# A two-layer gated attention and routed-MLP kernel: routing arithmetic woven between row statistics, the last group routed before the MLP, and a new opening order

## The chip, the cores and the metric

The kernel runs on one core of a Trainium2 chip. The metric is the device time of one launch in microseconds (us); lower is better.

## The reference, cut to what matters

```python
for l in range(2):                       # two layers, x is 4096 rows of 128
    x = x + tanh(g_xattn[l]) * attention_l(layernorm(x), ctx, ctx)   # 64 sequences of 64 rows
    x = x + tanh(g_ffn[l]) * mlp_l(layernorm(x))
# mlp_0: logits = x @ centroids.T; e = argmax(logits); own layernorm, gain and bias per expert;
#        relu(xn @ w1[e].T + b1[e]) @ w2[e].T + b2[e], gated by sigmoid(logit of e)
# mlp_1: logits = x @ wg_red.T @ unit(wg).T; e = argmax; score = softmax(logits).max;
#        (gelu(x @ w1[e] + b1[e]) @ w2[e] + b2[e]) * score
```

There are eight experts. Every row goes through one of them.

## The kernel before, in words

The 4096 rows are 32 tiles of 128 rows, in 8 groups of 4 tiles. Each layer has an attention part and an MLP part.

**Attention.** It is a loop of 8 steps (`attention` of each engine), one group in a step. TensorE (PE) makes `scores` of the step's group with 8 gate columns beside them, `project_k` and `project_v` for the next group, some filler matmuls (`keep_warm`, which do no useful work), the transposes `turn_probs` and `turn_queries`, the `ranks` of the group before, and `weigh_values`. ScalarE (ACT) takes the exponential, evicts and normalises. VectorE (DVE) begins a step with the row maximum `nmx` (L824). Then it works on the group before: `stats_b` (mean and variance of its new rows), `route_pick` (logits, argmax, one-hot; each instruction waits for the last one's semaphore through `link`), `route_slot` (the row's place in the sorted array). It ends with `stats_a` of coming groups, `shift_a`, `route_columns`, and `residual` (L732, L737), which writes the step's new rows. In layer 1 `route_score` writes a further column of the group before that, right behind `nmx`. `route_columns` waits for `pow_b`.

**GpSimd (POOL)** runs one queue in order. In step i of the attention it does `pow_a` (inverse roots for groups whose `stats_a` came one step before), two row scatters of group i-2 (`scatter_rows`, L375; each waits for that group's slots and columns), `pow_b` of group i-1 (L364), and the other two scatters. `tail` does the rest. Scatters of MLP output tiles (`scatter_out`, L410) stand between the last group's row scatters.

**MLP.** The sorted rows are read back as 39 tiles of one expert each. The first 13 tiles need only the rows of groups 0 to 4; tile 13 and later need every row scatter. SyncE (SP) loads each tile's rows (`load_rows`, 12 buffers) and expert weights (`load_stage`, 8 buffers). `load_rows(12)` waits for the first output scatter. PE does `turn_rows`, `first_product` (L1145) and `second_product` (L1156), ACT the activation, DVE `make_hat`, `make_rT`, `make_out`. In the kernel before, the last group (number 7) is routed inside the MLP: DVE does its statistics, pick, slots, columns and score between the tiles of loop turns -2 to 5, and PE its `ranks` after turn 1.

The program of each engine is written out by hand; the order in the code is the order on the engine, and semaphores join the engines.

Of the kernel before, what the change touches and what calls it, by code (L numbers as in the profile page):

```python
# [12 lines left out]
P = 128  # L13
# [11 lines left out]
def build(nc, t, out):  # L25
# [22 lines left out]
    STATS = (((3, 4), (5,), (6,), (7,)), ((2, 3, 4), (5, 6), (7,)))  # L48
# [3 lines left out]
    assert D == P and S * 2 == P and GT * TILES == P and ST % CHUNK == 0 and BATCHES[EARLY][1] - (E - 1) == CHUNK  # L52
# [6 lines left out]
    with ExitStack() as ctx:  # L59
# [23 lines left out]
        wsq, nsq, rn, gt = sb("wsq", [P, E]), sb("nsq", [P, E]), sb("rn", [P, E]), sb("gt", [P, E])  # L83
# [9 lines left out]
        minus_half = sb("minus_half", [P, 2, E])  # L93
# [129 lines left out]
        def _(sp):  # L223
# [22 lines left out]
            def mlp(l):  # L246
# [64 lines left out]
        def _(pool):  # L311
# [9 lines left out]
            def pow_a(l, g):  # L321
                pool.wait_ge(s_stA, n(l, g))
                part = tiles_of(g)
                pool.tensor_tensor(rA[:, part], pinA[:, part], minus_half[:, 0, 0:GT], ALU.pow).then_inc(s_powA, 1)  # L324

            pow_a(0, 0)
            pool.memset(X[:, :, D:D + E], 0.0).then_inc(s_xz, 1)
            pow_a(0, 1)
# [3 lines left out]
            pool.wait_ge(s_nmax, 1)  # L332
            pool.tensor_tensor(rn[:, :], nsq[:, :], minus_half[:, 0, 0:E], ALU.pow).then_inc(s_rn, 1)
            pool.memset(prT[1][:, :, :], 0.0).then_inc(s_const, 1)
            pow_a(0, 2)
# [22 lines left out]
            pool.memset(taken_end[:, E + 1:E + 2], float(CHUNK)).then_inc(s_const, 1)  # L358

# [19 lines left out]
            def attention(l):  # L379
# [3 lines left out]
                for i in range(G):  # L383
                    for g in stats_in_step(l, i - 1):
                        if l == 0 or i > 1:
                            pow_a(l, g)
                    if (l, i) == (1, 0):
                        for g in stats_in_step(1, 0):
                            pow_a(1, g)
# [848 lines left out]
```

## Time and profile before

| | us |
|---|---|
| median of 3 runs (lowest, highest) | 332.31 (331.85, 336.99) |
| the profiled execution's own time | 330.91 |
| its span, first to last instruction | 328.8 |
| PE busy | 276.5 (84%) |
| DVE busy | 225.2 (68%) |
| ACT busy | 190.8 (58%) |
| POOL busy | 183.2 (56%) |

The span is the time between the first and the last instruction in the trace; the execution's own time is a little longer. Busy shares are means over stages that differ: in the attention loops DVE and POOL are the busiest, in the MLPs PE. The mean granted TensorE clock is 0.941 of full speed.

### The profile page before, as it was taken

To read this page: it belongs to the slowest core of one execution; us is meant where nothing else is said; L and a number is where in the kernel's file an instruction comes from. 1 tells how busy PE (TensorE), PEld (TensorE's weight loads), DVE (VectorE), ACT (ScalarE), POOL (GpSimd) and SP (SyncE) were. 2 spreads that over 40 slices of the span, in tenths; PEclk is the share of its full clock that TensorE was granted. 3 is DMA by queue.
4 is the path that set the end of the run, shared out by engine and by line. 5 is a ranking of instruction groups with operands and counts; after the bars stand their busy time and mean duration, and the time that the engine had idled before them with its cause. 6 is when DMAs were issued, how large, how long until landed. Compare 5 with 4: busy or idle time off the path is not lost.

```text
span 328.8 us, 8466 instructions
## 1 busy us (share of the span) xinstructions
PE 276.5 (84%) x2212; PEld 238.4 (72%) x2212; DVE 225.2 (68%) x1060; ACT 190.8 (58%) x603; POOL 183.2 (56%) x204
## 2 busy tenths in 40 slices
PE   7777778737997999999998877884597989999990
PEld 6665556526996999999965444552497989999990
DVE  4589997896873576766675988888765735555650
ACT  2566767832685788778227457763266545565550
POOL 2273788786574455545523267776574735354553
PEclk9799999985999999999999979999578999999997
DMA  7993011148687898982090001113868578987810
GB/s 204 348 430 158 30 46 36 47 154 265 168 235 216 237 266 254 260 250 88 11 254 4 0 20 37 47 47 122 260 168 233 167 187 263 247 251 217 267 30 0
DMA packets 39965, 53.64 MB, mean 163 GB/s; under 512 B 5707, under 2 KB 26321, under 8 KB 39664
## 3 DMA queue, kind: packets, MB, share of 16 engines
q1 hardware_dynamic: 35088, 43.78, 45.9%
q0 software_dynamic: 4544, 8.93, 7.7%
q10 hardware_dynamic: 288, 0.40, 0.5%
q8 instruction: 20, 0.33, 0.4%
q14 instruction: 25, 0.20, 0.2%
HBM read 42.84 MB, written 11.16 MB: 164 GB/s over the span
## 4 chain that ended last, share of the span: by engine, by line
PE 36%; DVE 19%; issue 12%; DMA 11%; POOL 11%; SPq 7%; ACT 2%; POOLq 1%; DVEq 0%; ACTq 0%
PE pO L1156 12%; PE bank L1145 12%; DMA rows<-sorted_rows 7%; POOL sorted_rows L375 6%; POOL ROW L364 3%; DVE ROW L737 3%; SPq L217 3%; DMA sorted_rows<-ROW,slot 2%; SPq L256 2%; PE bank L974 2%; SPq L272 2%; DVE bnA L637 2%; PE bank L1135 2%; PE bank L1077 2%; PE pO L1065 2%
## 5 line engine op out<-in xcount | busy, mean ns | idle before, releaser
L540 ACT ACTIVATE hT<-bank,stage 128x128 f32<-128x128 f32 x312 | 88.3, 368 | 40.1 <-PE bank L1145 39.9
L1145 PE MATMUL bank<-rT,stage 128*128 128x128 f32 x624 | 88.3, 288 | 0.5 <-DVE rT L873 0.3
L1156 PE MATMUL pO<-W,hT 128*128 x624 | 83.0, 278 | 2.6 <-ACT hT L540 2.6
L1145 PEld LDWEIGHTS bank<-rT,stage 128*128 128x128 f32 x624 | 80.7, 202 | 1.9 <-DVE rT L873 0.8
L375 POOL DMA_INDIRECT sorted_rows<-ROW,slot x64 | 63.5, 991 | 31.6 <-issue 17.4
L1156 PEld LDWEIGHTS pO<-W,hT 128*128 128x128 f32 x624 | 76.5, 194 | 3.0 <-issue 3.0
L410 POOL DMA_INDIRECT out_dram<-ob,rows x39 | 37.9, 973 | 35.6 <-DVE ob L892 28.9
L410 POOL DMA_INDIRECT x_rows<-ob,rows x39 | 37.9, 971 | 32.6 <-DVE ob L892 22.9
L859 DVE TENSOR_SCALAR hat<-rows 128x128 f32<-128x128 f32 x78 | 28.0, 361 | 37.4 <-DMA rows<-sorted_rows 36.9
L478 ACT ACTIVATE xn<-X,nmA,rA 128x128 f32<-128x128 f32 x64 | 26.3, 483 | 19.4 <-DVE nmA L647 19.3
L324 POOL TENSOR_TENSOR rA<-pinA,minus_half 128x4 f32<-128x4 f32 x16 | 16.4, 1026 | 26.5 <-DVE pinA L642 26.4
L548 ACT ACTIVATE x2b<-rows 128x128 f32<-128x128 f32 x39 | 19.4, 497 | 17.3 <-DVE ob L892 16.9
L1135 PE MATMUL bank<-ident,hat 128*128 128x128 f32 x78 | 22.7, 296 | 7.4 <-DVE hat L859 7.3
L364 POOL TENSOR_TENSOR ROW<-pinB,minus_half 128x8 f32<-128x8 f32 (+1 forms) x16 | 22.0, 1375 | 8.4 <-DVE pinB L668 8.2
L885 DVE TENSOR_TENSOR yb<-pO,stage 128x128 f32<-128x128 f32 x78 | 22.0, 282 | 4.4 <-PE pO L1156 4.1
L1065 PE MATMUL pO<-ctxT,ident 128*128 128x512 f32 x38 | 20.3, 649 | 4.4 <-DVE ROW L737 4.4
L1028 PE MATMUL pO<-V,prT 128*128 128x137 f32 x128 | 21.0, 311 | 2.1 <-ACT prT L521 2.1
L1016 PEld LDWEIGHTS bank<-ident,pr 128*64 128x64 f32 x64 | 6.9, 120 | 19.5 <-ACT xg L509 16.0
L873 DVE TENSOR_SCALAR rT<-bank,stage 128x128 f32<-128x128 f32 x39 | 15.9, 407 | 6.3 <-PE bank L1135 5.7
L1028 PEld LDWEIGHTS pO<-V,prT 128*128 128x128 f32 x128 | 17.8, 207 | 2.7 <-ACT prT L521 2.7
L1016 PE MATMUL bank<-ident,pr 128*64 128x128 f32 x64 | 11.0, 300 | 10.4 <-ACT xg L509 10.4
L508 ACT ACTIVATE pr<-bank,nmx 128x64 f32<-128x64 f32 x64 | 14.7, 312 | 7.3 <-DVE nmx L824 7.3
(164 smaller groups left out, 410.3 us busy)
## 6 DMA issues: line engine op xcount, KB each, us to landing
stage<-in_EX_dram SPq DMA_DIRECT2D x78, 323.0 KB, 3.7
rows<-sorted_rows SPq DMA_DIRECT2D x78, 72.0 KB, 3.2
W<-in_W_dram SPq DMA_DIRECT2D x2, 2048.0 KB, 13.5
X<-in_x_dram SPq DMA_DIRECT2D x8, 256.0 KB, 6.2
ctxT<-in_ctxT_dram SPq DMA_DIRECT2D x8, 256.0 KB, 6.5
X<-x_rows SPq DMA_DIRECT2D x8, 256.0 KB, 5.0
sorted_rows<-pad_rows SPq DMA_DIRECT2D x18, 72.0 KB, 8.8
sorted_rows<-ROW,slot POOLq DMA_INDIRECT x64, 2.4
```

Source lines behind the costliest of these rows:

```text
L364: pool.tensor_tensor(ROW[:, t0:t1, C0:C0 + both].rearrange("p t c -> p c t"), pinB[:, 0:both, t0:t1], minus_half[:, 0:both, 0:t1 - t0], AL ...
L375: pool.indirect_dma_start(sorted_rows[l], bass.IndirectOffsetOnAxis(ap=slot[:, tt:tt + 1], axis=0), ROW[:, tt, :], None, bounds_check=DUMM ...
L410: pool.indirect_dma_start((x2_rows, out_rows)[l], bass.IndirectOffsetOnAxis(ap=rows[s % NR][:, ID:ID + 1].bitcast(I32), axis=0), ob[s % NO ...
L478: ins = act.activation(xn[c % 2][:, j, :], X[:, tt, 0:D], ACT.Identity, bias=nmA[:, tt:tt + 1], scale=rA[:, tt:tt + 1])
L540: ins = act.activation(hT[s % 3][:, part], pH[s % 3][:, part], func, bias=stage[s % NS][:, F + c:F + c + 1])
L859: dve.tensor_scalar(hat[s % 3][:, :], r[:, 0:D], r[:, C1:C1 + 1], r[:, C0:C0 + 1], ALU.subtract, ALU.mult).then_inc(s_hat, 1)
L885: dve.tensor_tensor(yb[s % 2][:, :], pO[:, s % 2, 0:D], stage[s % NS][:, F + FC + 2:SW], ALU.add).then_inc(s_yb, 1)
L1028: ins = pe.matmul(pO[:, j // 2, (j % 2) * VW:(j % 2 + 1) * VW], prT[g % 2][:, j, :], v, start=True, stop=True)
L1065: pe.matmul(pO[:, k % 2, :], ident[:, :], ctxT[:, 0:W], start=True, stop=True)
L1135: pe.transpose(pX[s % 2][:, 0:P], hat[s % 3][:, :], ident[:, :]).then_inc(s_rt, 1)
L1145: ins = pe.matmul(pH[s % 3][:, part], stage[s % NS][:, part], rT[s % 3][:, :], start=True, stop=True)
L1156: ins = pe.matmul(pO[:, s % 2, 0:D], hT[s % 3][:, c * P:(c + 1) * P], W2[l][:, bass.ds(experts[l][s] * F + c * P, P)], start=c == 0, stop= ...
```

## The change

- **Pick woven into statistics.** `stats_b` is gone. Its four statistics and four aggregate instructions now stand between the instructions of `route_pick`, in turn. In layer 1 the score of the group before (three instructions of `route_score`) is in the same weave. `pinB`, which `pow_b` waits for, comes near its end.
- **Last group routed at the attention's end.** On DVE `route_pick` and `route_slot` of group 7 come before the MLP loop, `route_columns` in its first turn; `later_counts` and `later_table` in turns -2 and 0, the score in turn 1. PE does `load_experts` and `ranks` of group 7 before the first tile. On POOL the eight row scatters of groups 6 and 7 come before any output scatter. In layer 1, ACT does that group's exponential before the first Gelu.
- **Fillers.** `keep_warm` runs one count in steps 1 to 7 of both layers (layer 1 had two in steps 0 to 6, layer 0 one in steps 2 to 6), into another PSUM bank, and waits for the earlier copy of the probabilities instead of the new rows. Three fillers ahead of layer 1's first `turn_queries` are gone.
- **Opening.** DVE does the query weights of layer 0 first and the gate columns before the second statistics. POOL writes all its constants before the first `pow_a`. PE turns the rows before it projects the values. Layer 1's key weights, gate norm and statistics of groups 2 and 3 move behind the first scores; layer 1's gate columns and value bias go from DVE in step 0 to ACT and PE at the start of MLP 0 (`next_gate`).
- **POOL's roots.** `pow_a` can do two groups in one instruction of 8 columns: groups 3 and 4, and 6 and 7, in layer 0; 3 and 4, and 5 and 6, in layer 1.
- **SP** loads expert weights for tiles 8 to 11 between pairs of pad fills, and 12 behind them (8 and 9 came before the fills).

```diff
-    STATS = (((3, 4), (5,), (6,), (7,)), ((2, 3, 4), (5, 6), (7,)))
+    STATS = (((3, 4), (5,), (6, 7)), ((2, 3, 4), (5, 6), (7,)))
...
-                load_stage(NS)
-                load_stage(NS + 1)
                 sp.wait_ge(s_toti, l + 1)
                 for e in range(E):
                     fill_pad(e)
-                    if e % 2 and NS + 2 + e // 2 < CHUNK:
-                        load_stage(NS + 2 + e // 2)
+                    if e % 2:
+                        load_stage(NS + e // 2)
+                load_stage(CHUNK - 1)
...
+            def pow_a(l, g, count=1):
+                pool.wait_ge(s_stA, n(l, g + count - 1))
+                part = slice(g * GT, (g + count) * GT)
+                pool.tensor_tensor(rA[:, part], pinA[:, part], minus_half[:, 0, 0:count * GT], ALU.pow).then_inc(s_powA, count)
...
+            for g in range(3):
+                pow_a(0, g)
...
             def tail(l):
                 first = (G - 2) * GT
-                scatter_rows(l, first, first + 3)
+                scatter_rows(l, first, first + 2)
                 pow_b(l, NB - 1)
-                scatter_rows(l, first + 3, first + GT)
-                for s in range(3):
-                    scatter_out(l, s)
-                for k in range(GT):
-                    scatter_rows(l, first + GT + k, first + GT + k + 1)
-                    scatter_out(l, 3 + k)
+                scatter_rows(l, first + 2, first + 2 * GT)
...
@@ scalar
             def mlp(l):
+                if l == 0:
+                    next_gate()
+                if l == 1:
+                    columns(1, NB - 1)
...
-                    if s == 3:
-                        columns(l, NB - 1)
+                    if (l, s) == (0, 3):
+                        columns(0, NB - 1)
...
@@ vector
-            def route_pick(l, b):
+            def route_pick(l, b, scored=None):
...
                 root = mark(dve.tensor_tensor(rAi[:, sl], pinA[:, sl], rA[:, sl], ALU.mult))
+                if scored is not None:
+                    ss = slice(*BATCHES[scored])
+                    dve.wait_ge(s_cact, nb_(l, scored))
+                    sums = mark(dve.reduce_sum(gsum[:, ss], ge[:, ss, :], X_AXIS))
+                dve.wait_ge(s_x1, nb_(l, b))
+                part_stats(t0)
+                after(root)
+                done = mark(dve.tensor_tensor(lg[:, sl, :], xg[:, sl, :], rAi[:, sl].unsqueeze(2).to_broadcast(te), ALU.mult))
+                if scored is not None:
+                    after(sums)
+                    sums = mark(dve.reciprocal(grec[:, ss], gsum[:, ss]))
+                part_stats(t0 + 1)
+                after(done)
+                done = mark(dve.tensor_tensor(lg[:, sl, :], lg[:, sl, :], ROW[:, sl, OG:OG + E], ALU.add))
+                part_stats(t0 + 2)
+                after(done)
+                done = mark(dve.reduce_max(top[:, sl], lg[:, sl, :], X_AXIS))
+                if scored is not None:
+                    after(sums)
+                    dve.tensor_scalar(ROW[:, ss, C4], grec[:, ss], tanh_g[:, 3:4], None, ALU.mult).then_inc(s_cols, 1)
+                stats = mark(part_stats(t0 + 3))
...
@@ vector, first_groups
+                prep_query(0)
                 prep_center()
                 stats_a(0, 0)
-                prep_query(0)
+                gate_columns()
                 shift_a(0, 0)
                 stats_a(0, 1)
-                gate_columns(0)
-                value_bias(0)
+                value_bias()
                 shift_a(0, 1)
-                evict_v(0, 0)
                 prep_query(1)
                 gate_norm()
-                stats_a(0, 2)
-                gate_scale()
+                evict_v(0, 0)
...
@@ vector, mlp
+                route_pick(l, NB - 1, NB - 2 if l == 1 else None)
+                route_slot(l, NB - 1)
                 for i in range(-4, ST + 1):
...
+                    if i == -4:
+                        route_columns(l, NB - 1)
                     if i == -2:
+                        later_counts(l)
...
@@ tensor
             def keep_warm(count, l, g):
-                wait_group(pe, s_x1, l, g)
+                wait_group(pe, s_pTc, l, g)
                 for k in range(count):
-                    pe.matmul(pO[:, k % 2, :], ident[:, :], ctxT[:, 0:W], start=True, stop=True)
+                    pe.matmul(pP[:, :], ident[:, :], ctxT[:, 0:W], start=True, stop=True)
...
-                    fill_time(3)
                     turn_queries(1, 0)
...
-                    elif l == 1 and i < G - 1:
-                        keep_warm(2, l, i - 1)
-                    elif 1 < i < G - 1:
+                    if i >= 1:
                         keep_warm(1, l, i - 1)
...
             def mlp(l):
-                pe.wait_ge(s_w2[l], 16)
+                load_experts(l, 0, CHUNK)
                 pe.wait_ge(s_kc, n(l, G - 1))
                 pe.wait_ge(s_vc, n(l, G - 1))
+                if l == 0:
+                    prep_gate(1)
+                ranks(l, NB - 1)
+                if l == 0:
+                    prep_value(1)
+                pe.wait_ge(s_w2[l], 16)
```

## Rows read from the trace of the kernel before

**Rows 1.** Windows: us, then busy us (count) of PE, PEld, DVE, ACT, POOL; clock; DMA.
```profile
112.00:159.00 47.00, 47.00 (x422) 46.96 (x421) 30.46 (x98) 38.12 (x126) 24.43 (x26) 1.00 0.73 212
190.60:194.30 3.70, 3.66 (x7) 1.65 (x8) 3.36 (x21) 1.69 (x7) 1.63 (x2) 0.58 0.06 20
```

**Rows 2.** Timeline of the opening: start, duration, instruction, idle before and what ended it.
```profile
1.59 4.64 PE L1083 MATMUL pO<-ident 128*128 128x128 f32 x20 [1.59 <-POOL ident L315]
...
17.34 0.42 DVE L824 TENSOR_REDUCE nmx<-bank 128x4 f32<-128x256 f32 x1
...
24.35 0.41 DVE L824 TENSOR_REDUCE nmx<-bank 128x4 f32<-128x256 f32 x1
```

**Rows 3.** Timeline of POOL's queue and DVE's wait for it, attention of layer 0.
```profile
34.01 1.19 POOL L375 DMA_INDIRECT sorted_rows<-ROW,slot  x1 [2.45 <-issue]
...
40.68 1.07 POOL L324 TENSOR_TENSOR rA<-pinA,minus_half 128x4 f32<-128x4 f32 x1
...
48.44 1.07 POOL L324 TENSOR_TENSOR rA<-pinA,minus_half 128x4 f32<-128x4 f32 x1
...
53.73 0.17 DVE L709 TENSOR_TENSOR zz<-top,ROW 128x4 f32<-128x4 f32 x1 [1.47 <-POOL ROW L364]
...
65.84 1.70 POOL L364 TENSOR_TENSOR ROW<-pinB,minus_half 128x8 f32<-128x8 f32 x1
```

**Rows 4.** Timeline of the attention loop of layer 1, steps 2 and 4.
```profile
190.64 3.26 PE L1065 MATMUL pO<-ctxT,ident 128*128 128x512 f32 x4 [2.29 <-DVE ROW L737]
...
205.82 0.41 DVE L824 TENSOR_REDUCE nmx<-bank 128x4 f32<-128x256 f32 x1
...
206.57 0.29 DVE L724 TENSOR_SCALAR ROW<-grec,tanh_g 128x4 f32<-128x4 f32 x1
...
207.72 0.96 POOL L375 DMA_INDIRECT sorted_rows<-ROW,slot  x1 [0.86 <-DVE ROW L724]
...
209.97 1.05 POOL L364 TENSOR_TENSOR ROW<-pinB,minus_half 128x4 f32<-128x4 f32 x1
...
212.49 0.42 DVE L824 TENSOR_REDUCE nmx<-bank 128x4 f32<-128x256 f32 x1
```

**Rows 5.** Timeline where attention hands over to MLP, and of the MLPs' waits and ends.
```profile
76.13 1.16 DVE L737 SCALAR_TENSOR_TENSOR ROW<-pO,rden,X 128x136 f32<-128x136 f32 x4
...
78.64 2.08 PE L1145 MATMUL bank<-rT,stage 128*128 128x128 f32 x8 [0.29 <-DVE rT L873]
...
102.10 0.33 PE L1135 MATMUL bank<-ident,hat 128*128 128x128 f32 x1 [1.41 <-DVE hat L859]
...
156.22 2.95 PE L1156 MATMUL pO<-W,hT 128*128 x24
...
234.33 1.16 DVE L737 SCALAR_TENSOR_TENSOR ROW<-pO,rden,X 128x136 f32<-128x136 f32 x4
...
236.82 2.08 PE L1145 MATMUL bank<-rT,stage 128*128 128x128 f32 x8 [0.17 <-DVE rT L876]
...
252.57 2.02 PE L1156 MATMUL pO<-W,hT 128*128 x8 [2.01 <-ACT hT L540]
...
317.95 2.84 PE L1156 MATMUL pO<-W,hT 128*128 x24
```

**Rows 6.** Timeline of the opening of layer 1's attention.
```profile
169.33 1.65 ACT L478 ACTIVATE xn<-X,nmA,rA 128x128 f32<-128x128 f32 x4 [2.25 <-DVE nmA L647]
...
173.19 0.60 PE L982 MATMUL bank<-ident,xn 128*128 128x128 f32 x4
```

**Rows 7.** Timeline of one group's statistics and pick, layer 0, step 3.
```profile
40.09 0.86 DVE L652 BATCH_NORM_STATS2 bnB<-ROW 128x6 f32<-128x128 f32 x4
...
42.07 0.19 DVE L672 TENSOR_REDUCE top<-lg 128x4 f32<-128x32 f32 x1
...
42.29 0.19 DVE L673 TENSOR_TENSOR hit<-lg,top 128x32 f32<-128x32 f32 x1
...
43.19 0.23 DVE L683 TENSOR_REDUCE oh<-oh 128x8 bf16<-128x40 bf16 x1
```

More of the change, by code:

```diff
@@ L383, in attention @@
                 for i in range(G):
-                    for g in stats_in_step(l, i - 1):
-                        if l == 0 or i > 1:
-                            pow_a(l, g)
+                    made = stats_in_step(l, i - 1)
+                    if made and (l == 0 or i > 1):
+                        pow_a(l, made[0], len(made))
                     if (l, i) == (1, 0):
-                        for g in stats_in_step(1, 0):
-                            pow_a(1, g)
+                        pow_a(1, 2)
+                        pow_a(1, 3, 2)
                     if i >= 2:
@@ L417, in _ @@
                 tail(l)
-                for s in range(3 + GT, ST):
+                for s in range(ST):
                     scatter_out(l, s)
@@ L526, in attention @@
                         normalise(l, i + 2)
+                    if (l, i) == (0, 0):
+                        act.activation(half_g[:, :], tanh_g[:, 2:3], ACT.Copy, scale=0.5)
                     b = batch_after(i - 1)
@@ L648, in shift_a @@
                                          ).then_inc(s_nm, 1)
-            def stats_b(l, g):
-                for tt in range(g * GT, (g + 1) * GT):
-                    ins = dve.bn_stats(bnB[:, tt, :], ROW[:, tt, 0:D])
-                link(ins)
-                for tt in range(g * GT, (g + 1) * GT):
-                    ins = dve.bn_aggr(ROW[:, tt, C1:C1 + 2], bnB[:, tt, :])
-                return mark(ins)
-            def route_pick(l, b):
+            def route_pick(l, b, scored=None):
                 t0, t1 = BATCHES[b]
@@ L665, in route_pick @@
                 root = mark(dve.tensor_tensor(rAi[:, sl], pinA[:, sl], rA[:, sl], ALU.mult))
+                if scored is not None:
[19 more added lines that the diff above has]
+                stats = mark(part_stats(t0 + 3))
+                after(done)
+                done = mark(dve.tensor_tensor(hit[:, sl, :], lg[:, sl, :], top[:, sl].unsqueeze(2).to_broadcast(te), ALU.is_equal))
+                after(stats)
+                whole_stats(t0)
+                after(done)
+                done = mark(dve.tensor_tensor(hit[:, sl, :], hit[:, sl, :], of_e, ALU.mult))
+                whole_stats(t0 + 1)
+                after(done)
+                done = mark(dve.tensor_reduce(first[:, sl], hit[:, sl, :], X_AXIS, ALU.min))
+                whole_stats(t0 + 2)
+                stats = mark(whole_stats(t0 + 3))
+                after(done)
+                dve.tensor_tensor(oh[b][:, 1:, :], first[:, sl].unsqueeze(2).to_broadcast(te), of_e, ALU.is_equal
+                                  ).then_inc(s_oh, 1)
+                after(stats)
                 if l == 0:
@@ L825, in attention @@
                     b = batch_after(i - 1)
-                    if l == 1 and batch_after(i - 2) is not None:
-                        route_score(1, batch_after(i - 2))
-                    if i >= 1:
-                        dve.wait_ge(s_x1, n(l, i - 1))
-                        ready = stats_b(l, i - 1)
-                        if b is not None:
-                            after(ready)
-                            route_pick(l, b)
+                    if b is not None:
+                        route_pick(l, b, b - 1 if l == 1 and b >= 1 else None)
                     if (l, i) == (0, 0):
-                        gate_columns(1)
-                        value_bias(1)
+                        gate_floor()
+                        stats_a(0, 2)
+                        stats_a(0, 3)
+                        shift_a(0, 2)
                     if l == 0 and i + 1 < G:
```

140 lines of the change are left out of this document (64 added, 76 removed).

## The prediction

> **What bounds the kernel now.** I read the windows by stage first, then the timeline of each stage, then the waits.
>
> In the middle of MLP 0 TensorE is busy for 47.0 of 47.0 us [rows 1]. A tile is 17 matmuls (one turn, eight, eight), so 422 of them are 24.8 tiles, 1.895 us each; 39 tiles need 73.9 us. MLP 0 runs from 78.64 to 159.17 (156.22 + 2.95), 80.5 us, so it loses 6.6; MLP 1 from 236.82 to 320.79, 84.0 us, and loses 10.1 [rows 5]. Part is a start at the low clock (eight matmuls take 2.08); part is waits: for a row tile late from DRAM (1.41 at tile 12 of MLP 0), and in MLP 1 for ACT, which breaks off for group 7's exponential (2.01).
>
> In layer 0's attention POOL is the bound from 34.01 on. Between two `pow_a`, 40.68 and 48.44, it does one `pow_a`, four scatters and one `pow_b` without a gap, 7.76 us; DVE waits 1.47 us for its `pow_b` before the columns [rows 3]. Ahead of 34.01 the opening's order is the bound: the first row maximum comes at 17.34, the second at 24.35 [rows 2].
>
> In layer 1 a loop through two engines sets the step, 6.67 us from 205.82 to 212.49 [rows 4]: `nmx`; the score is written at 206.57 and done at 206.86 (1.04 after `nmx` began); POOL's first scatter at 207.72 (0.86 later); a second scatter and `pow_b` from 209.97 (2.25 later) to 211.02; then DVE's columns and `residual`, and `nmx` again 1.47 later. 1.04 + 0.86 + 2.25 + 1.05 + 1.47 = 6.67.
>
> **Opening, and attention of layer 0.** I replay the new order with the old durations. TensorE's warm-up ends at 6.23 [rows 2], and the weight products follow at once, since the query weights are ready before that. The first group's shift is at about 7.9, because the gate copies now stand ahead of it; normalising (1.65, as in [rows 6]) ends at 9.6, turning at 10.7, projecting values at 12.6, DVE's eviction at 13.4. That is the first `nmx`: -3.9. POOL's constants end at about 5, ahead of the first statistics (about 6), so moving them costs nothing; without that cover at most their 3.3. Step 0 takes in two statistics and the gate floor, and loses the gate columns and value bias: about 7.6 for 7.0. The second `nmx` is at 21.0, not 24.35. Step 1 has the woven pick (next part, -1.0, half of it lost to waits for `evict_v`): first scatter 30.05, not 34.01 (-3.95). Behind it POOL stays the bound. A root of 8 columns takes 1.70 against 1.07 for 4 [rows 3]: one merged `pow_a` inside the chain saves 2 x 1.07 + 0.17 of issue - 1.70 = 0.6. So `pow_b` of group 5 (65.84) comes 4.6 earlier. In the last step `weigh_values` ends last, not POOL; the pick ahead of it is 1.1 shorter: attention ends at 71.6, not 77.29 (-5.7).
>
> **The weave.** Linked instructions start 0.22 apart (42.07, 42.29), four unlinked statistics take 0.86; from the first statistic to the last pick instruction (40.09 to 43.42) is 3.33 us [rows 7]. Woven, a statistic (0.2) or aggregate (0.08) fills each link, and I get 2.3: -1.0. The sum goes by these rows. The Trainium skill, "VectorE: DVE Perf Modes", sections "The DRAIN you can't avoid" and "Rules for kernel authors", speaks against it: a semaphore between chained instructions is said to cost nothing extra, so that only their number counts; by it the weave would save nothing (third rival). The 0.22 against 0.2 for an instruction four times as long says otherwise here.
>
> **Hand-over of layer 0.** From the end of `residual` to the first product is 78.64 - 77.29 = 1.35 now [rows 5]. New: pick 2.4, `ranks` on TensorE and slots to 3.4, `make_hat`; then DVE waits in `route_columns` for `pow_b` of group 7, with hat 1 and rT 0 queued behind it, and TensorE behind those. POOL has two scatters of group 5 and two of group 6 first (from 69.7, 1.25 each) and then 1.70: 76.65. Columns, hat and rT take 1.0: first product 77.7, 6.05 after the attention. The saving shrinks to 0.95. The 13 expert loads at the MLP's start show in no row: I bound them by 0 and 13 x 0.29 = 3.8 (the wait ahead of tile 0's product [rows 5]); either end lies under these 6 us, taken at 0. The next layer's gate work on ACT (some 2 us) lies there too; both uncovered would cost 1 to 2.
>
> **MLP 0.** The eight row scatters no longer alternate with output scatters. But the last four wait for ACT's columns behind tile 3 (10.8 after the first product), the first output scatter for those (16.8), and `load_rows(12)` for that (19.7, landing about 22.9). It is needed by 20.4 (fp 11 at 21.1 less hat and rT): 2.9 are lost there, more than now; but the loads of tile 13 and later then follow at SP's pace (1.65 a tile) and are no longer late. First product to end: 73.9 + 1.6 (low clock) + 2.9 = 78.4 instead of 80.5. MLP 0 ends at 77.7 + 78.4 = 156.1: -3.1. SP's new order of fills and expert loads (0.9 an issue) ends before 96, ahead of that wait: nothing; 0.9 each if not.
>
> **Opening of layer 1.** Rows are normalised at 170.98 (169.33 + 1.65), but the turn comes at 173.19, behind three fillers [rows 6]. Without them it comes at once: -2.2. DVE is free by then; next late is the row maximum itself.
>
> **Attention of layer 1.** Step 0 has no fillers ahead of `turn_probs`: -0.6 (four matmuls; they take 3.26 at the low clock [rows 4], about half of that at full, and DVE's statistics hide a part). Step 1 is bound by DVE: weave, -1.0. From step 2 on the loop above holds. In the weave the score's last instruction stands behind three statistics and three pick instructions: counting 0.33 for `nmx`, 0.08, 0.11, 3 x 0.2, 3 x 0.1, 0.07, it starts 1.47 after `nmx` and ends at 1.70, not 1.04. Everything on POOL shifts by 0.66: 7.33 a step. The six steps from 190.5 (the fillers of step 2 start at 190.64) to the attention's end at 235.49 take 45.0 now [rows 4, 5], because some are longer for reasons that go: fillers at the low clock in step 2, DVE's serial work in the table's step. They become 6 x 7.33 + 0.1 = 44.1: -0.9. Sum: -2.5.
>
> **MLP 1.** Same hand-over: score of group 6 done 1.37 after `residual`, scatter 0.86 later, two of them 2.25, `pow_b` 1.05 to 5.53, columns, hat, rT: first product 6.3 after, for 1.33: +4.95. Of the 10.1 lost, the break of ACT and the low clock behind it (3.9) go, since the exponential now comes before the first Gelu; the wait for row tile 13 too. I keep 4.6 (low clock 2.65, the rest late rows): -5.5. Net -0.5.
>
> **Sum.** -3.1 - 2.2 - 2.5 - 0.5 = -8.3 on the profiled execution's 330.91: 322.6. It ran 0.4% under the median of 332.31, so on the median 324.0. A kernel with no change measures within about 2%, so 325.7 is the limit of "faster".
>
> **Rivals.**
> 1. The score is not later in the weave, and the layer-1 loop is bound by DVE: about 6.2 a step, 6 x 1.1 = 6.6 less, 317.4. For it: DVE's sum is that short. Against: POOL waits 0.86 for the score in every such step [rows 4].
> 2. The clock falls in layer 1. With half the fillers, TensorE does nothing between filler and `turn_probs` for about 2 us in each step. In step 1 of the kernel before it stood idle 2.29 us and then ran at 0.58 of full speed, near the 1.2 GHz level [rows 1, 4]; four fillers took 3.26. `weigh_values` at that clock takes 1.0 more and ends last: 0.3 to 0.7 a step, 2 to 4 in all: 326 to 328. The Trainium skill, "TensorE: Matmul & The Clock Gate", section "HAM oscillation — how this bites in real kernels", says that such a cost is paid again at each gap; the price above is from rows.
> 3. The weave saves nothing: +1.0 in step 1 of each layer and in the last of layer 0, +0.65 in each of six layer-1 loops and the last hand-over: 7.5, 331.5.
> 4. Slower: the hand-overs aren't won back. First products come 4.7 and 4.95 later behind the attention, and the output scatters wait behind all row scatters, so that `load_rows(12)` lands later than I think. From 20.4 us after the first product each us late is lost 1:1. At 26 instead of 22.9 in MLP 0 and under 20.4 in MLP 1 that is 3 and 5.6; with MLP 1's other waits as now (5.5): +14, 338. For it: 1.41 at this very tile [rows 5]. Against: SP's chain of fills, which held it then, is earlier.
>
> **Chances.** Forecast 0.47 (its own range 319 to 329), rival 1 0.14, rival 2 0.24, rival 3 0.08, rival 4 0.07. Faster by over 2%: 0.14 + 0.72 of the forecast's + a little of rival 2, 0.53. Slower by over 2% (over 339): part of rival 4, 0.05. Same: 0.42. The range 315.5 to 332 leaves out rival 4 and the edges.
>
> **What would show it.** First `nmx` near 13.4; first scatter near 30; attention 0 ending near 71.6, and first product 6 later, DVE's `zz` and `gd` waiting for `pow_b` there. Steps of 7.3 in layer 1 with the score done 1.7 after `nmx`, and the clock there at full. Fewer waits of `hat` for rows behind tile 13. Wrong if layer-1 steps come to 6.2 or 8, or if either MLP runs much longer than 78.4 from its first product.

## The result, and the profile after

The changed kernel takes 321.55 us (median of 4 runs, 319.65 to 322.05). The kernel before takes 334.51 in the same comparison (332.5 to 333.5 in those further down), and the ratio is 0.963, interval 0.952 to 0.974: 3.7% faster. Ratios are of means of fast executions; one slow one each of the kernel before (336.99) and of the root-first kernel further down (317.55) is in the medians and not in the ratios. The profiled execution of the changed kernel takes 319.65 with a span of 317.9; before it was 330.91 with 328.8, so 10.9 of span are gone where 8.3 were forecast.

The span falls into nine stretches, each read from the timeline between two instructions (us):

| stretch | before | forecast | after |
|---|---|---|---|
| start to first `nmx` | 17.34 | 13.4 | 11.91 |
| to the end of layer 0's last `residual` | 59.95 | 58.2 | 57.27 |
| to the first product of MLP 0 | 1.35 | 6.1 | 5.90 |
| to the end of MLP 0 | 80.53 | 78.4 | 79.65 |
| to the first `nmx` of layer 1 | 16.17 | 14.0 | 14.03 |
| to the end of layer 1's last `residual` | 60.15 | 57.7 | 57.27 |
| to the first product of MLP 1 | 1.33 | 6.3 | 6.23 |
| to the end of MLP 1 | 83.97 | 78.5 | 77.57 |
| to the end of the span | 8.01 | 8.0 | 8.07 |

The timeline of the kernel after, with the lines that answer to [rows 2 to 7]:

```profile
11.91 0.41 DVE L859 TENSOR_REDUCE nmx<-bank 128x4 f32<-128x256 f32 x1
...
19.12 0.41 DVE L859 TENSOR_REDUCE nmx<-bank 128x4 f32<-128x256 f32 x1
...
19.52 0.28 DVE L666 BATCH_NORM_STATS2 bnB<-ROW 128x6 f32<-128x128 f32 x1
...
21.56 0.22 DVE L718 TENSOR_REDUCE oh<-oh 128x8 bf16<-128x40 bf16 x1
...
27.78 1.19 POOL L373 DMA_INDIRECT sorted_rows<-ROW,slot  x1 [2.51 <-issue]
...
68.02 1.16 DVE L774 SCALAR_TENSOR_TENSOR ROW<-pO,rden,X 128x136 f32<-128x136 f32 x4
...
74.11 0.17 DVE L746 TENSOR_TENSOR zz<-top,ROW 128x4 f32<-128x4 f32 x1 [1.66 <-POOL ROW L362]
...
75.08 2.08 PE L1176 MATMUL bank<-rT,stage 128*128 128x128 f32 x8
...
97.12 0.33 PE L1164 MATMUL bank<-ident,hat 128*128 128x128 f32 x1 [1.57 <-DVE hat L893]
...
164.85 1.65 ACT L471 ACTIVATE xn<-X,nmA,rA 128x128 f32<-128x128 f32 x4 [2.21 <-DVE nmA L655]
...
166.56 0.66 PE L1010 MATMUL bank<-ident,xn 128*128 128x128 f32 x4 [0.21 <-ACT xn L471]
...
196.90 0.41 DVE L859 TENSOR_REDUCE nmx<-bank 128x4 f32<-128x256 f32 x1
...
198.34 0.22 DVE L693 TENSOR_SCALAR ROW<-grec,tanh_g 128x4 f32<-128x4 f32 x1
...
199.41 0.97 POOL L373 DMA_INDIRECT sorted_rows<-ROW,slot  x1 [1.44 <-DVE ROW L693]
...
201.68 1.06 POOL L362 TENSOR_TENSOR ROW<-pinB,minus_half 128x4 f32<-128x4 f32 x1
...
204.17 0.41 DVE L859 TENSOR_REDUCE nmx<-bank 128x4 f32<-128x256 f32 x1
```

Statistics and pick take 2.26 (19.52 to 21.78) where they took 3.33 [rows 7]. In layer 1 the loop closes as forecast: the score is done 1.66 after `nmx` (198.56), the scatter follows 0.85 later, the root 2.27 after that and 1.06 long, `nmx` 1.43 behind it: 7.27. In the hand-over DVE waits 1.66 for `pow_b`, with the first `rT` behind it. And tile 12 still waits for its rows, 1.57, as it did [rows 5].

One caution for all traces below: an MLP whose code is unchanged differs between executions. From the attention's end to the MLP's end, MLP 0 took 85.6 to 87.9 in three kernels with the same code there, and MLP 1 took 83.6 to 85.4 in four. Differences under 2.5 us in an MLP are read from medians, not from one trace.

### The profile page after: what moved, and what is told of

The parts are those of the page before. It is cut to its first block, busy times and chain, and to the rows that moved or that the text cites. A ratio compares the mean times of both kernels' runs of the same rounds, so it can differ in the third digit from the quotient of the medians.

```text
span 317.9 us, 8432 instructions
## 1 busy us (share of the span) xinstructions
PE 267.4 (84%) x2196; PEld 234.4 (74%) x2196; DVE 211.1 (66%) x1056; ACT 189.9 (60%) x606; POOL 181.7 (57%) x200
## 4 chain that ended last, share of the span: by engine, by line
PE 38%; DVE 18%; POOL 14%; issue 13%; DMA 8%; SPq 4%; ACT 3%; POOLq 1%; DVEq 0%; ACTq 0%
PE bank L1176 16%; PE pO L1187 15%; POOL sorted_rows L373 8%; POOL ROW L362 5%; DMA rows<-sorted_rows 4%; DVE ROW L774 3%; DVE bnA L645 3%; PE bank L1164 2%; DVE bnB L666 2%; DMA x_rows<-ob,rows 2%; SPq L217 2%; PE pO L1111 1%; DMA out_dram<-ob,rows 1%; DVE mvA L648 1%; SPq L256 1%
## 5 line engine op out<-in xcount | busy, mean ns | idle before, releaser
L1176 PE MATMUL bank<-rT,stage 128*128 128x128 f32 x624 | 87.2, 285 | 0.0
L1187 PE MATMUL pO<-W,hT 128*128 x624 | 82.0, 275 | 0.0
L1176 PEld LDWEIGHTS bank<-rT,stage 128*128 128x128 f32 x624 | 79.5, 200 | 1.3 <-DVE rT L907 0.7
L403 POOL DMA_INDIRECT x_rows<-ob,rows x39 | 37.9, 972 | 29.4 <-DVE ob L926 19.7
L893 DVE TENSOR_SCALAR hat<-rows 128x128 f32<-128x128 f32 x78 | 27.8, 356 | 37.0 <-DMA rows<-sorted_rows 35.6
L1044 PEld LDWEIGHTS bank<-ident,pr 128*64 128x64 f32 x64 | 6.0, 115 | 33.8 <-ACT xg L500 33.7
L323 POOL TENSOR_TENSOR rA<-pinA,minus_half 128x4 f32<-128x4 f32 (+1 forms) x12 | 14.8, 1232 | 24.5 <-DVE pinA L650 24.5
L1164 PE MATMUL bank<-ident,hat 128*128 128x128 f32 x78 | 22.9, 294 | 6.5 <-DVE hat L893 5.5
L1056 PE MATMUL pO<-V,prT 128*128 128x137 f32 x128 | 22.5, 326 | 2.6 <-ACT prT L512 2.5
L1056 PEld LDWEIGHTS pO<-V,prT 128*128 128x128 f32 x128 | 19.0, 220 | 3.9 <-ACT prT L512 3.6
L774 DVE SCALAR_TENSOR_TENSOR ROW<-pO,rden,X 128x136 f32<-128x136 f32 x64 | 18.5, 352 | 0.6
```

What stands on the lines that cost most here:

```text
L403: pool.indirect_dma_start((x2_rows, out_rows)[l], bass.IndirectOffsetOnAxis(ap=rows[s % NR][:, ID:ID + 1].bitcast(I32), axis=0), ob[s % NO ...
L774: ins = dve.scalar_tensor_tensor(ROW[:, tt, 0:D + E], pO4[:, j // 2, j % 2, 0:D + E], rden[:, tt:tt + 1], X[:, tt, :], ALU.mult, ALU.add)
L893: dve.tensor_scalar(hat[s % 3][:, :], r[:, 0:D], r[:, C1:C1 + 1], r[:, C0:C0 + 1], ALU.subtract, ALU.mult).then_inc(s_hat, 1)
L1056: ins = pe.matmul(pO[:, j // 2, (j % 2) * VW:(j % 2 + 1) * VW], prT[g % 2][:, j, :], v, start=True, stop=True)
L1164: pe.transpose(pX[s % 2][:, 0:P], hat[s % 3][:, :], ident[:, :]).then_inc(s_rt, 1)
L1176: ins = pe.matmul(pH[s % 3][:, part], stage[s % NS][:, part], rT[s % 3][:, :], start=True, stop=True)
```

## The experiments

All are edits of the changed kernel. The columns: median; a step of layer 1 (`nmx` of step 4 to step 5); from the attention's end to the MLP's end, layers 0 and 1; from SP's issue of the first row load to that of row tile 12, layers 0 and 1.

| kernel | us | step | MLP 0 | MLP 1 | rows 0 to 12 |
|---|---|---|---|---|---|
| before | 334.51 | 6.67 | 81.9 | 85.3 | 26.9, 28.4 |
| changed | 321.55 | 7.27 | 85.6 | 83.8 | 28.5, 27.8 |
| score ahead | 318.30 | 6.67 | 86.1 | 83.8 | 27.3, 27.4 |
| + unwoven | 323.73 | 6.68 | 85.7 | 84.2 | 30.9, 30.9 |
| old hand-over 0 | 321.77 | 7.26 | 88.1 | 83.9 | 28.3, 27.4 |
| no filler in layer 1 | 320.88 | 7.25 | 87.9 | 83.6 | 30.7, 27.1 |
| root first | 316.31 | 6.12 | 88.0 | 85.9 | 27.4, 26.7 |
| columns early | 319.48 | 7.26 | 85.5 | 85.4 | 27.0, 27.5 |
| fillers in hand-overs | 320.58 | 7.27 | 85.6 | 84.6 | 28.7, 27.2 |
| these three | 314.43 | 6.12 | 84.9 | 86.3 | 26.8, 26.7 |
| root first, columns early | 314.46 | 6.13 | 86.8 | 83.7 | 26.9, 27.0 |
| + half the fills on ACT | 310.32 | 6.08 | 82.9 | 84.8 | 23.8, 26.6 |
| + four more loads on SP | 320.78 | 6.14 | 90.4 | 87.2 | 30.7, 30.8 |
| + half the fills, fillers | 310.17 | 6.13 | 83.7 | 82.5 | 24.3, 25.4 |

In four kernels part of the layer-0 figure in the last column is SP's wait for the first output scatter: 2.0 in the changed one and in the one with fillers, 3.7 in the unwoven one, 3.4 in the one with no filler in layer 1.

### Is the loop of layer 1 closed through POOL and the score?

```diff
                 if scored is not None:
-                    ss = slice(*BATCHES[scored])
-                    dve.wait_ge(s_cact, nb_(l, scored))
-                    sums = mark(dve.reduce_sum(gsum[:, ss], ge[:, ss, :], X_AXIS))
+                    route_score(l, scored)
...
-                    sums = mark(dve.reciprocal(grec[:, ss], gsum[:, ss]))
...
-                    dve.tensor_scalar(ROW[:, ss, C4], grec[:, ss], tanh_g[:, 3:4], None, ALU.mult).then_inc(s_cols, 1)
```

> The changed kernel, except that in layer 1 the score (sum, reciprocal, product) of the group before is done in one piece ahead of the woven statistics and pick, not spread through them. Theory of the prediction (layer 1's step is a loop through POOL that begins when the score is done): the score is done 1.04 after the row maximum instead of 1.66, so steps 2 to 7 of layer 1 take 6.67 instead of 7.27 to 7.35 (6 x -0.62 = -3.7), and the hand-over to MLP 1 becomes shorter by 0.6; in all -4.3, 315.3 against the profiled 319.65. Rival (VectorE or the chain through TensorE and ACT sets the step): the pick ends 0.3 later, nothing is won, steps stay at 7.3 or become 0.3 longer: 319.6 to 321.5.

Measured: 318.30 (317.51 to 318.58), -3.3. The timeline of this kernel, one loop:

```profile
203.35 0.41 DVE L851 TENSOR_REDUCE nmx<-bank 128x4 f32<-128x256 f32 x1
...
204.18 0.24 DVE L753 TENSOR_SCALAR ROW<-grec,tanh_g 128x4 f32<-128x4 f32 x1
...
205.28 0.97 POOL L373 DMA_INDIRECT sorted_rows<-ROW,slot  x1 [0.85 <-DVE ROW L753]
...
207.54 1.06 POOL L362 TENSOR_TENSOR ROW<-pinB,minus_half 128x4 f32<-128x4 f32 x1
...
210.02 0.41 DVE L851 TENSOR_REDUCE nmx<-bank 128x4 f32<-128x256 f32 x1
```

The score is done 1.07 after `nmx`, and everything behind it comes 0.6 earlier: 6.67. Only two of the six steps reach 6.67; the others take 7.07, 6.83, 7.38 (where DVE makes the tile table) and 7.00, and three of these turn out to be held by DVE in the next run. So the loop as forecast is right, and the score's place in the weave cost 3.3.

### What is the weave itself worth?

```diff
-                part_stats(t0)
-                after(root)
-                done = mark(dve.tensor_tensor(lg[:, sl, :], xg[:, sl, :], rAi[:, sl].unsqueeze(2).to_broadcast(te), ALU.mult))
-                part_stats(t0 + 1)
-                after(done)
...
+                for tt in range(t0, t1):
+                    ins = part_stats(tt)
+                link(ins)
+                for tt in range(t0, t1):
+                    ins = whole_stats(tt)
+                link(ins)
...
+                link(dve.tensor_tensor(lg[:, sl, :], xg[:, sl, :], rAi[:, sl].unsqueeze(2).to_broadcast(te), ALU.mult))
...
```

> As the run before it (score ahead), and the weave is undone: four statistics, four aggregates, then the seven pick instructions, each linked to the one before, as in the kernel before; the order of everything else stays new. Theory: from the first statistic to the count behind the pick 3.3 instead of 2.3. Where POOL's loop sets the step (layer 1 from step 2 on) that lies in VectorE's slack and costs nothing: 6.67 a step as with the weave. It costs 1.0 in step 1 of each layer, about 1.1 at the end of layer 0's attention and 1.0 in the hand-over of each layer at most: +2 to +4 against the score-ahead kernel, so within 2 of the changed kernel. Rival 1 (the weave pays in every step): +1.0 in 14 steps, +10 or more against the score-ahead kernel. Rival 2 (a link costs no time of its own, only the number of instructions counts): the two kernels agree within 0.5.

Measured: 323.73 (322.37 to 324.51), +5.4 against the kernel with the score ahead. The same 18 instructions take 3.27 in a row:

```profile
19.64 0.86 DVE L666 BATCH_NORM_STATS2 bnB<-ROW 128x6 f32<-128x128 f32 x4
...
21.56 0.19 DVE L689 TENSOR_REDUCE top<-lg 128x4 f32<-128x32 f32 x1
21.78 0.19 DVE L690 TENSOR_TENSOR hit<-lg,top 128x32 f32<-128x32 f32 x1
...
22.68 0.23 DVE L700 TENSOR_REDUCE oh<-oh 128x8 bf16<-128x40 bf16 x1
```

Steps that POOL's loop holds don't change (6.67 and 6.68). The 5.4 lie in steps that DVE holds: 7.62 for 6.62, 8.92 for 7.99 and 8.02 for 6.94 in layer 0 (where one step is shorter, 7.57 for 8.17), 8.59 for 7.59, 7.84 for 7.07, 8.12 for 7.38, 7.71 for 7.00 in layer 1; in the two traces the attentions are 3.3 and 3.2 longer. There are more such steps than I expected (+2 to +4 in all). The second rival falls: linked instructions in a row start 0.22 apart (21.56, 21.78), and in the weave of the changed kernel two of them start no further apart with an aggregate between them (0.21 to 0.22), and 0.29 or 0.30 apart with a statistic:

```profile
20.60 0.17 DVE L696 TENSOR_TENSOR hit<-lg,top 128x32 f32<-128x32 f32 x1
20.72 0.18 DVE L669 BATCH_NORM_AGGREGATE ROW<-bnB 128x2 f32<-128x6 f32 x1
20.82 0.18 DVE L700 TENSOR_TENSOR hit<-hit,iota_e 128x32 f32<-128x32 f32 x1
```

The changed kernel, whose weave also holds the score, is only 2.2 faster by medians than this unwoven one, and the intervals of the two overlap (0.966 to 0.974 for the unwoven one): the score's place gives back 3.3 of the 5.4. The Trainium skill, "VectorE: DVE Perf Modes", section "Rules for kernel authors", advises to cut the number of chained instructions, not the semaphores; here the number of instructions stayed and 5.4 us hung on their order, so by the measurement the number alone does not decide.

### Does the early routing of the last group cost layer 0 anything?

```diff
-                route_pick(l, NB - 1, NB - 2 if l == 1 else None)
-                route_slot(l, NB - 1)
                 for i in range(-4, ST + 1):
...
+                    if i == 0 and old:
+                        route_pick(l, NB - 1, NB - 2 if l == 1 else None)
+                    if i == 2 and old:
+                        route_slot(l, NB - 1)
-                    if i == -4:
+                    if i == (3 if old else -4):
                         route_columns(l, NB - 1)
...
+                    if i == 1 and old:
+                        ranks(l, NB - 1)
```

> The changed kernel, except that in layer 0 the last group is picked, ranked and given its slots between the first tiles of the MLP, with the row scatters between the first output scatters, as in the kernel before; layer 1 stays changed. Theory: the first product comes 1.4 after the attention's end instead of 5.9, the MLP then takes 80.5 from its first product instead of 79.65, so that from the attention's end to the MLP's end it takes 81.9 instead of 85.55: -3.7, 316 against the profiled 319.65. Rival (the early routing is paid back inside the MLP): the MLP's waits for rows grow by as much as the hand-over shrinks, 319 to 321.

(`old` is layer 0; POOL's `tail` there is that of the kernel before.) Measured: 321.77 (320.90 to 325.12): no gain. The forecast of -3.7 falls. So the early routing of the last group brings layer 0 nothing either. The first product comes 3.37 after the attention, not 1.4, and DVE waits at three of the first tiles for their rows:

```profile
71.82 0.34 DVE L903 TENSOR_SCALAR hat<-rows 128x128 f32<-128x128 f32 x1
74.38 0.58 DVE L903 TENSOR_SCALAR hat<-rows 128x128 f32<-128x128 f32 x1 [2.22 <-DMA rows<-sorted_rows]
...
77.62 0.35 DVE L903 TENSOR_SCALAR hat<-rows 128x128 f32<-128x128 f32 x1 [1.35 <-DMA rows<-sorted_rows]
...
80.06 0.35 DVE L903 TENSOR_SCALAR hat<-rows 128x128 f32<-128x128 f32 x1 [1.77 <-DMA rows<-sorted_rows]
```

(This profiled execution began 2.4 later, first `nmx` at 14.31, ahead of anything that was edited.) The attention now ends so early that the row loads are not there. From its first product the MLP then takes 84.70, not 80.5: TensorE waits 1.12 for ACT, and 1.30, 1.19 and 0.81 around tiles 10 to 13. The 5.9 of the hand-over replace such waits; that is the rival's case, as far as one trace shows it.

### Does the clock in layer 1's loop matter?

```diff
-                        keep_warm(1, l, i - 1)
+                        keep_warm(0 if l == 1 else 1, l, i - 1)
```

> The changed kernel without TensorE's one filler matmul in each step of layer 1's attention. Theory (POOL's loop sets the step, TensorE has about 1.7 us of slack in it): the clock falls to its lower level in most of these steps, the probabilities times values take about 2.2 instead of 1.2, and the step stays at 7.3: within 1 us of the changed kernel (319 to 321). Rival (the clock sets the step): 0.3 to 0.7 more in each of seven steps, 2 to 5 in all, 322 to 325.

Measured: 320.88 (319.60 to 322.08), no difference. Windows of layer 1's loop (columns as in [rows 1]), the kernel after and then this one:

```profile
192.00:214.00 22.00, 17.09 (x134) 11.22 (x132) 14.56 (x100) 14.60 (x44) 15.14 (x16) 0.92 0.12 41
```

```profile
192.00:214.00 22.00, 15.37 (x125) 12.31 (x126) 14.57 (x99) 14.51 (x42) 16.17 (x17) 0.77 0.12 41
```

The granted clock falls from 0.92 to 0.77, and the steps from step 2 on stay at 7.25 to 7.40. `weigh_values` takes 1.9 to 2.2 in four of the eight steps, in the changed kernel 1.8 to 2.2 in three, and 1.21 in the others; a step with 2.17 and the next one, with 1.21, both take 7.26. So TensorE has slack here as long as POOL sets the step. A loop with every step at the low clock was not made.

### Can POOL's loop be opened?

```diff
-                    if i >= 2:
-                        scatter_rows(l, (i - 2) * GT, (i - 2) * GT + 2)
+                    if i >= 3:
+                        scatter_rows(l, (i - 3) * GT + 2, (i - 2) * GT)
                     if i >= 1:
                         pow_b(l, i - 1)
                     if i >= 2:
-                        scatter_rows(l, (i - 2) * GT + 2, (i - 1) * GT)
+                        scatter_rows(l, (i - 2) * GT, (i - 2) * GT + 2)
```

> The changed kernel with POOL's order changed in both layers: in each step the root of the group just routed comes ahead of the two row scatters of the group before it, not behind them (last two scatters of the group before that, root, first two scatters of the next); at the end the last root comes right behind the scatters of group 5. Theory (layer 1's step is a loop through POOL, because its root is queued behind two scatters that wait for the score): the root then waits for nothing but the statistics, POOL's own work sets the step, 5.83 from the first of four scatters to the end of the last, and 0.3: 6.1 to 6.2 instead of 7.27, -5 to -6.6 in six steps; hand-over 1 shorter by 1.9; in layer 0 the root two scatters earlier, -1 to -2.5 by the attention's end, of which the row loads may take back a part. In all -8 to -11: 309 to 312 against the profiled 319.65. Rival (VectorE, or the chain row maximum, exponential, transposes, values, residual, is only just shorter than POOL's loop): steps of 6.7 as with the score ahead, -4 in all, 315 to 316.

Measured: 316.31 (312.67 to 317.55), -5.2. The attention does what was expected: POOL without a gap, its roots 6.10 to 6.31 apart, two steps of 6.12 and the others 5.84 to 7.11, layer 1's attention 51.79 for 57.27, the first product 1.6 sooner after it.

```profile
203.98 0.97 POOL L373 DMA_INDIRECT sorted_rows<-ROW,slot  x1 [0.30 <-issue]
204.96 1.07 POOL L362 TENSOR_TENSOR ROW<-pinB,minus_half 128x4 f32<-128x4 f32 x1
206.23 1.04 POOL L373 DMA_INDIRECT sorted_rows<-ROW,slot  x1 [0.20 <-issue]
```

But the 9 us that the attentions (2.0 and 5.5) and the second hand-over won are not all in the total: from their first products MLP 0 takes 81.92, not 79.65, and MLP 1 81.22, not 77.57, with a new wait of 2.50 for the hat of tile 12. In this trace the MLP's middle didn't come earlier with its start.

### What holds tile 12?

```diff
-                if l == 1:
-                    columns(1, NB - 1)
+                columns(l, NB - 1)
                 for s in range(ST):
...
-                    if (l, s) == (0, 3):
-                        columns(0, NB - 1)
```

> The changed kernel, except that ACT makes the last group's columns of layer 0 ahead of the MLP's first tile (where it waits 4.2 for the first product), not behind tile 3. Theory (step 'load_rows(12) is late' of the prediction): POOL waits 9.1 there, and the first output scatter, the load of row tile 12 and its hat come late by it; without that wait row tile 12 is loaded about 6 earlier, TensorE's waits at tiles 12 and 13 (1.57, 0.21) go, and the MLP takes 77.9 instead of 79.65: -1.8, 317.9. Rival (the loads are at SP's pace by then, behind fills and expert loads, so that the tile is late all the same): 0, 319 to 320.5.

Measured: 319.48 (318.50 to 321.31): the rival, or too little to tell. POOL's wait of 9.1 is gone, SP no longer waits for the output scatter, and yet it issues row tile 12 at 93.51, for 94.68, because eight fills and ten expert loads stand ahead of it. TensorE's wait there is 1.79.

The other loss at the MLP's start, the low clock, is tested with fillers:

```diff
+                fill_time(3)
                 ranks(l, NB - 1)
...
                         turn_rows(i + 3)
+                    if i == -3:
+                        fill_time(2)
```

> The changed kernel with five filler matmuls on TensorE in each hand-over: three ahead of the last ranks, two behind the first row transpose. Theory (term 'low clock' of the prediction): TensorE's work over the 6 us of the hand-over keeps or brings the clock to its upper level, so that the first tiles of the MLPs no longer run at 2.08, 1.33 (layer 0) and 2.0, 1.91, 1.91, 1.19 (layer 1) for eight matmuls but at 1.06: -1.2 in layer 0, -2.7 in layer 1, together -3.9, 315.7 against the profiled 319.65. Rivals: the first tiles wait for row loads anyhow in layer 0, so only layer 1 wins, -2.7, 317; or the fillers end too late or are too few for the clock to rise, and only delay the ranks: 0 to +1, 319.7 to 320.7.

Measured: 320.58 (320.02 to 320.71): no gain. The windows from the first product of MLP 1, after and with fillers, and DVE's line at tile 12 with fillers:

```profile
232.26:239.00 6.74, 6.74 (x36) 6.74 (x36) 4.30 (x20) 4.13 (x13) 1.39 (x2) 0.56 0.53 152
```

```profile
232.23:239.00 6.77, 6.77 (x61) 6.77 (x61) 6.09 (x29) 5.41 (x17) 1.45 (x2) 1.00 0.58 174
```

```profile
253.47 0.35 DVE L893 TENSOR_SCALAR hat<-rows 128x128 f32<-128x128 f32 x1 [4.72 <-DMA rows<-sorted_rows]
```

The clock is 1.00 and not 0.56, the first tiles are 2.7 sooner done, and TensorE then waits 2.42 at tile 12. In layer 0 the MLP ends at 154.7 with fillers and without.

> The changed kernel with the three edits of the other kernels beside it: root ahead of the scatters, ACT's columns ahead of MLP 0, fillers in both hand-overs. Theory: in the attention of layer 1 the gain stays whole; in the hand-overs a shorter wait leaves less room for fillers, and in layer 0 the row loads set the first tiles. 9 for the order of POOL, 1.5 for the columns, 2.5 for the fillers: 306 to 308. Rival (row loads take back what layer 0 wins, and the fillers fail): 310 to 312.

Measured, the three edits together: 314.43 (313.85 to 315.99), slower than either expectation. The attention's gain is whole, the others' is not: TensorE waits 2.68 at tile 12 of MLP 0 and 2.55 in MLP 1.

### SP's queue, relieved and loaded

Between the first row load and row tile 12, SP issues 30 DMAs: 12 row tiles, 10 expert loads, 8 fills, mostly 0.83 apart. Base of the last runs is root first with columns early:

> The changed kernel with two of the earlier edits: root ahead of the scatters, ACT's columns ahead of MLP 0; no fillers in the hand-overs. It is the base of the three runs beside it. Theory (new, from the runs so far: an MLP's middle is tied to SP's queue, which issues row tile 12 about 27 us after the first row load whatever the first product does): as the root-first kernel in the attentions, layer 0's row tile 12 no longer behind the output scatter but still behind SP's queue: 0 to -1 against the root-first kernel's 316.3, 315.3 to 316.3. Rival (the columns' lateness was the whole wait at tile 12): -2, 314.3.

Measured: 314.46 (312.66 to 315.64), nearer to the rival's time but within the spread of root first alone; SP still issues row tile 12 at 93.38, and TensorE waits 2.28 there. Against this base, half the fills go to ACT, which waits for the first product at that time, or SP gets four loads more:

```diff
-                for e in range(E):
+                for e in range(E // 2, E):
                     fill_pad(e)
-                    if e % 2:
-                        load_stage(NS + e // 2)
+                    load_stage(NS + e - E // 2)
...
+                for e in range(E // 2):
+                    end = load_table(act, tot_i, e, 1, E * REGION * P - P)[0]
+                    act.dma_start(sorted_rows[l][bass.ds(end, P), :], pad_rows[:, :]).then_inc(s_fill, 16)
                 columns(l, NB - 1)
...
@@ vector, mlp
                 route_slot(l, NB - 1)
+                later_counts(l)
...
-                    if i == -2:
-                        later_counts(l)
```

(An expert load now follows every fill on SP, and DVE makes the counts earlier.)

> As the base beside it, and in each layer ACT's queue issues four of the eight pad fills ahead of its first tile, SP the other four (the counts they need are read out right behind the slots). Theory (SP's queue sets row tile 12): SP issues four DMAs less, 4 x 0.83 = 3.3, before that tile, so that TensorE's wait at tile 12 (2.0 to 2.7 in each MLP) goes: -2 to -2.5 in each layer, -4 to -5, about 311; ACT's first tile may come up to 1 later in each layer, which takes back a part. Rival (the DMA engines or the output scatters set the rows' landing): no gain, and ACT's delay costs 0 to 2: 315 to 317.5.

```diff
                     fill_pad(e)
+                    if e < 4:
+                        extra_load(l, e)
```

> As the base beside it, and in each layer SP issues four more small loads among the fills (72 KB each, into tiles that nobody reads; nothing of the computation is left out). Theory (SP's queue sets row tile 12): 4 x 0.83 = 3.3 more before row tile 12 in each layer, all of it in TensorE's wait there (2 to 2.7 becomes 5.3 to 6): +6 to +6.6, 321.5 to 322.5. Rival (the rows' landing is set by DMA engines or scatters, SP's queue has slack): 0 to +1, 315 to 317.

Measured: 310.32 (309.40 to 312.16), -4.1, and 320.78 (319.19 to 323.25), +6.3. SP's lines for the first row load and row tile 12 of layer 0, base, half the fills and four more:

```profile
66.44 0.33 SPq L272 DMA_DIRECT2D rows<-sorted_rows  x1
...
93.38 0.33 SPq L272 DMA_DIRECT2D rows<-sorted_rows  x1
```

```profile
68.50 0.33 SPq L272 DMA_DIRECT2D rows<-sorted_rows  x1
...
92.29 0.33 SPq L272 DMA_DIRECT2D rows<-sorted_rows  x1
```

```profile
67.06 0.33 SPq L274 DMA_DIRECT2D rows<-sorted_rows  x1
...
97.74 0.33 SPq L274 DMA_DIRECT2D rows<-sorted_rows  x1
```

(The execution with half the fills also began about 2 later, first `nmx` at 14.31.) 26.9, 23.8 and 30.7: four DMAs are 3.1 to 3.7, and the end of MLP 0 moves with them (86.8, 82.9 and 90.4 after the attention). From the issue of row tile 12 to its `hat` it is 3.80, 4.30 and 3.55, so the tile comes late because it is issued late; and with half the fills on ACT the bytes that the DMA engines move are the same. The same queue also loads the expert weights: with four more loads TensorE waits 2.23 at tile 12, and 2.80 at the first products of the two tiles ahead, where DVE waits for weights:

```profile
93.90 0.41 DVE L913 TENSOR_SCALAR rT<-bank,stage 128x128 f32<-128x128 f32 x1 [2.82 <-DMA stage<-in_EX_dram]
```

In layer 1 four more loads cost as much (30.8 for 27.0), but the relief is only 0.4, since SP then waits 2.6 for the first output scatter: that is late next. So the -4.1 is won in layer 0, not in both layers as expected. The Trainium skill, "Trainium Kernel Development and Optimization", section "Key Constraints", says that issuing DMAs from several engines saves only the sequencer's issue time; that fits, as the issue time is what was short here.

> As the kernel with half of the fills on ACT's queue, and five filler matmuls on TensorE in each hand-over as in the earlier run with fillers, where they brought the clock up and won nothing. Theory (they won nothing because SP's queue set tile 12): with 3.3 less on SP, of which the base's wait used 2 to 2.7, about 1 us per layer of the earlier tiles is kept: -1 to -2 against the kernel with half of the fills on ACT, 309 to 310. Rival (the fillers themselves cost what they win): 0 to +1 against it.

Measured: 310.17 (309.89 to 312.42), the same as without fillers. In layer 0 the three fillers, at the low clock, took 5.47 and held back the ranks, so that the first product came 8.74 after the attention, not 6.11; MLP 0 then ran 74.97 from its first product, nearly the 73.9 of its matmuls. In layer 1 the trace shows 82.5 for 84.8. Whether fillers and relief add up isn't resolved. This kernel (0.934 of the kernel before, 0.926 to 0.942) and the one with half the fills on ACT (0.931, 0.924 to 0.938) are the fastest; the changed one is at 0.963.

## Why the prediction was right

324.0 was forecast and 321.55 measured, and the range held it. The mechanisms were those of the forecast case, except in MLP 0, where part of the reason was missing. The span fell by 2.6 more than forecast: chiefly 1.5 in the opening, 0.9 in attention 0 and 0.9 in MLP 1, against 1.3 less in MLP 0. The opening's order, the fillers taken out ahead of layer 1, the roots of 8 columns and layer 1's early routing have no run of their own; what they are worth is read from the two traces.

- **Opening**: -5.4, forecast -3.9. The order did what was said; the size was off. 0.5 of the 1.5 missed lies in the first shift and the normalising, over at 9.06 for 9.6. The other 0.9 lies in the row turn and the value projection: my replay took them at 1.1 and 1.9 from the timeline of before, but there they ran at a low clock, behind an idle stretch. Timeline and window of the kernel before, and the window after:

```profile
10.42 2.15 PE L974 MATMUL bank<-WvX,ctxT 128*128 128x136 f32 x8 [1.14 <-DVE biasx L619]
12.36 1.06 PE L982 MATMUL bank<-ident,xn 128*128 128x128 f32 x4
```

```profile
9.40:12.00 2.60, 1.58 (x7) 1.61 (x8) 0.87 (x5) 0.68 (x2) 0.79 (x4) 0.67 1.11 355
```

```profile
9.00:12.00 3.00, 2.68 (x31) 2.23 (x31) 2.06 (x10) 3.00 (x8) 0.87 (x1) 1.00 1.10 357
```

  At a granted clock of 1.00 they take 0.66 and 1.19.
- **Attention 0**: 57.27, forecast 58.2. The weave took 2.26 (forecast 2.3) and the first scatter came 6.2 earlier (27.78).
- **Hand-overs**: 5.90 and 6.23, forecast 6.05 and 6.3, with DVE waiting for `pow_b` as said. (For its end in layer 0 the terms, 69.7 + 4 x 1.25 + 1.70, make 76.4, not 76.65.)
- **MLP 0**: 79.65, forecast 78.4; here the reason was incomplete. The chain to row tile 12 ran as said: POOL waits 9.1 for ACT's columns, and SP issues the tile 19.6 after the first product (forecast 19.7). From first product to first product, less 1.9 a tile, tile 12 cost 1.9 and not 2.9 (the terms, 22.9 less 20.4, make 2.5). But tiles 13 to 18, put down as "no longer late", cost another 2.2: their row loads were issued 1.7 to 2.4 apart, not 1.65, and DVE waited for most of them:

```profile
99.20 0.42 DVE L893 TENSOR_SCALAR hat<-rows 128x128 f32<-128x128 f32 x1 [1.21 <-DMA rows<-sorted_rows]
...
108.22 0.35 DVE L893 TENSOR_SCALAR hat<-rows 128x128 f32<-128x128 f32 x1 [1.75 <-DMA rows<-sorted_rows]
```

  I also put tile 12's lateness down to the output scatter alone and took SP's queue for free ("ends before 96"). The runs show that the queue is nearly as late as the scatter (93.5 and 94.7), so that a start of the MLP, its clock and its hand-over can move by some us without moving its end. Hence the long hand-over in layer 0, priced at +4.7, cost nothing that the old one would have saved.
- **Layer 1's opening**: -2.1, forecast -2.2. **Its loop**: 57.27, forecast 57.7, with 7.26 to 7.35 a step for 7.33. **MLP 1**: -6.4, forecast -5.5; TensorE's wait for ACT (2.01 [rows 5]) is gone.
- **Rivals.** DVE-bound steps of 6.2: not seen, since POOL waited 1.44 for the score; with POOL's order changed steps of 6.12 came, but there POOL is the engine without a gap. The clock: it was not at full as forecast (0.92 from 192 to 214; before, 0.94 in that window), it fell in some steps, and a kernel in which it fell further kept its steps. A weave that saves nothing: refuted, 5.4. Slower by late rows: the place was right (tile 12 and behind it), the price about 4, inside MLP 0.

## What to carry to other kernels

Before pricing a stage that starts earlier, look for the queue that runs at its own pace beside it: here 30 DMA issues of SP fixed the middle of MLP 0, and faster tiles ahead of it only waited longer. Where a step is a loop through an in-order queue, first ask what stands in that queue ahead of the instruction that closes the loop; moving one root ahead of two scatters won more than the score's place. And take no duration from a stretch at a low clock for a version in which the idle time ahead of it is gone.

## What was not expected of the hardware

SP's queue needs about 0.83 us for each of these DMAs, though a line shows only 0.33 busy; four fills on ACT took 3.28. A `pow` of 4 columns on POOL takes 1.05 and of 8 columns 1.70. Raising the clock from 0.56 to 1.00 in the first 6.7 us of an MLP gave no time back.
